# Constants, tile 1's h and two remainders of adjacency pieces move to GpSimd, with a new order up to tile 4

## The edit

GpSimd computes the scalar constants (C_IQ, C_SUP0, C_IQ2, C_W, C_SUP, C_OUT), which VectorE computed. It also makes h of tile 1 (h_i) from the relu'd tile and the lo parts of pieces 0 and 2. Tile 1's transposed h is bounded by VectorE (bound_hT(1)) instead of copied by ScalarE (copy_T(1)). TensorE does tile 1's transposes between the third and fourth matmul of support(0), and 16 warm-up matmuls instead of 20 after tile 0's. ScalarE splits piece 0 ahead of relu_sup(0). VectorE's order up to tile 4 is new. Left out below are declarations of semaphores.

```diff
@@ -51,7 +51,7 @@
     TURN = 8
     SLOTS = 4
-    WARM_SUMS, WARM_FIRST, WARM_T = 16, 4, (20, 0)
+    WARM_SUMS, WARM_FIRST, WARM_T = 16, 4, 16
     RAW = 7
     PARTS = 3
     RING = 4
...
@@ -245,16 +249,25 @@
         def wait_h(eng, j):
-            if j < EARLY:
-                eng.wait_ge(hq_ready, j + 1)
+            if j == 0:
+                eng.wait_ge(hq_ready, 1)
+            elif j == 1:
+                eng.wait_ge(h_by_pool, 1)
             else:
                 eng.wait_ge(h_ready, j - EARLY + 1)
         def wait_hT(eng, j):
-            if j < EARLY:
-                eng.wait_ge(hqT_ready, j + 1)
+            if j == 0:
+                eng.wait_ge(hqT_ready, 1)
             else:
-                eng.wait_ge(hqT_bounded, j - EARLY + 1)
+                eng.wait_ge(hqT_bounded, j)
+
+        def wait_lo_piece(eng, p):
+
+            if p in (0, 2):
+                eng.wait_ge(lo_by_pool, p // 2 + 1)
+            else:
+                eng.wait_ge(lo_piece, 1 if p == 1 else p - 1)
         def wait_hi(eng, k):
@@ -265,7 +278,9 @@
         def wait_lo(eng, k):
             if k <= GT:
-                eng.wait_ge(lo_piece, 4 * (k + 1))
+                wait_lo_piece(eng, 4 * k + 3)
+                if k == 0:
+                    eng.wait_ge(lo_by_pool, 2)
             else:
                 eng.wait_ge(lo_ready, k - GT)
@@ -469,9 +484,8 @@
             act.wait_ge(w_bias, 1)
             round_w(2)
             round_w(3)
-            copy_T(1)
+            split_piece(0)
             relu_sup(0)
-            split_piece(0)
             relu_sup(1)
             split_piece(1)
             round_h(2)
@@ -568,15 +582,44 @@
             def inverse_root(a, m):
                 nc.gpsimd.tensor_tensor(rs[:, a:a + m], ve[:, a:a + m], minus_half[:, 0:m], ALU.pow).then_inc(r_ready, 1)
+            def cc(i):
+                return cn[:, i:i + 1]
+
+            def scs(i):
+                return w_sb[:, 0, D + i:D + i + 1]
+
+            def lo_of_piece(p):
+                pool.wait_ge(hi_piece, p + 1)
+                cols = slice(p * PIECE, (p + 1) * PIECE)
+                nc.gpsimd.tensor_tensor(lo[:, 0, cols], raw[:, 0, cols], hi[:, 0, cols],
+                                        ALU.subtract).then_inc(lo_by_pool, 1)
+
+
+            pool.wait_ge(w_in[0], 16)
+            nc.gpsimd.tensor_scalar(cc(C_IQ), scs(S_AA), 1.0 / ACT_LEVELS, None, ALU.mult).then_inc(const_part, 1)
+            nc.gpsimd.tensor_scalar(cc(C_SUP0), scs(S_AA), 1.0 / WGT_LEVELS, scs(S_WA), ALU.mult,
+                                    ALU.mult).then_inc(const_part, 1)
+            pool.wait_ge(const_part, 1)
+            nc.gpsimd.tensor_tensor(cc(C_IQ2), cc(C_IQ), cc(C_IQ), ALU.mult).then_inc(consts_ready, 1)
             pool.wait_ge(half_ready, 1)
             mean_of_sum(0)
             var_of_squares(0)
             inverse_root(0, 1)
+
+            nc.gpsimd.tensor_scalar(cc(C_W), cc(C_RWA), WGT_LEVELS, None, ALU.mult).then_inc(consts_ready, 1)
+            pool.wait_ge(const_part, 2)
+            nc.gpsimd.tensor_tensor(cc(C_SUP), cc(C_SUP0), cc(C_RAA2), ALU.mult).then_inc(consts_ready, 1)
             mean_of_sum(1)
             pool.wait_ge(w_var, 1)
             nc.gpsimd.tensor_tensor(ws(W_ROOT), ws(W_VAR), minus_half[:, 0:1], ALU.pow).then_inc(w_root, 1)
             var_of_squares(1)
             inverse_root(1, 1)
+
+            pool.wait_ge(relu_ready, 2)
+            pool.wait_ge(r_ready, 2)
+            nc.gpsimd.tensor_scalar(h_i[:, 1, :], ring[:, 1, :], rs[:, 1:2], ACT_LEVELS, ALU.mult,
+                                    ALU.min).then_inc(h_by_pool, 1)
+            lo_of_piece(0)
             for n in range(EARLY + 1, FIRST + 1):
                 a, m = first_ln[n - 1]
                 centre(n, a, m)
@@ -585,6 +628,12 @@
                 pool.wait_ge(nm_ready, n)
                 pool.wait_ge(r_ready, n)
                 nc.gpsimd.tensor_tensor(nb[:, a:a + m], nm[:, a:a + m], rs[:, a:a + m], ALU.mult).then_inc(nb_ready, 1)
+                if n == EARLY + 1:
+                    lo_of_piece(2)
+            nc.gpsimd.tensor_tensor(cc(C_OUT0), cc(C_RSC), scs(S_SCALE), ALU.mult).then_inc(const_part, 1)
+            pool.wait_ge(const_part, 3)
+            nc.gpsimd.tensor_scalar(cc(C_OUT), cc(C_OUT0), 1.0 / ACT_LEVELS, scs(S_AA2), ALU.mult,
+                                    ALU.mult).then_inc(const_out, 1)
             for s in range(GT, T):
                 n = FIRST + 1 + s - GT
                 centre(n, *second_ln[s - GT])
@@ -736,16 +785,6 @@
                 dve.wait_ge(w_in[0], 16)
                 chain(nc.vector.reciprocal(cn[:, C_RSC:C_RAA2 + 1], w_sb[:, 0, D:D + 4]))
                 nc.vector.tensor_scalar(cc(C_QIN), cc(C_RAA), ACT_LEVELS, None, ALU.mult).then_inc(qin_ready, 1)
-                nc.vector.tensor_scalar(cc(C_IQ), scs(S_AA), 1.0 / ACT_LEVELS, None, ALU.mult)
-
-            def constants():
-                nc.vector.tensor_scalar(cc(C_W), cc(C_RWA), WGT_LEVELS, None, ALU.mult)
-                nc.vector.scalar_tensor_tensor(cc(C_SUP0), scs(S_AA), 1.0 / WGT_LEVELS, scs(S_WA), ALU.mult, ALU.mult)
-                nc.vector.tensor_tensor(cc(C_IQ2), cc(C_IQ), cc(C_IQ), ALU.mult)
-                chain(nc.vector.tensor_tensor(cc(C_OUT0), cc(C_RSC), scs(S_SCALE), ALU.mult))
-                nc.vector.tensor_tensor(cc(C_SUP), cc(C_SUP0), cc(C_RAA2), ALU.mult)
-                nc.vector.scalar_tensor_tensor(cc(C_OUT), cc(C_OUT0), 1.0 / ACT_LEVELS, scs(S_AA2), ALU.mult,
-                                               ALU.mult).then_inc(consts_ready, 1)
             def wait_x(t):
                 for n, (a, m) in enumerate(x_loads):
@@ -790,8 +829,9 @@
                 else:
                     dve.wait_ge(h_turned[j % 2], 16 * ((j - TURN) // 2 + 1))
                     turned = h_iT[:, j % 2, :, :].rearrange("p k i -> p (k i)")
-
-                dve.wait_ge(sup_in_psum, j - 1)
+                if j >= 2:
+
+                    dve.wait_ge(sup_in_psum, j - 1)
                 nc.vector.tensor_scalar(h_qT[:, j % 2, :], turned, 0.0, ACT_LEVELS, ALU.max, ALU.min).then_inc(hqT_bounded, 1)
             def quantise_sup(i):
@@ -847,7 +887,6 @@
             first_constants()
             chain(w_stats(1))
             nc.vector.bn_aggr(w_half[:, :], w_st[:, 0:KD // 2, :].rearrange("p k s -> p (k s)")).then_inc(w_sum, 1)
-            constants()
             w_stats(2)
             after = step(w_stats(3))
             dve.wait_ge(w_tot, 1)
@@ -868,30 +907,28 @@
             stats(2)
             dve.wait_ge(w_root, 1)
             dve.wait_ge(dve_chain, after)
-            dve.wait_ge(consts_ready, 1)
+            dve.wait_ge(consts_ready, 3)
             W = D * D
             chain(nc.vector.tensor_scalar(ws(W_SCALE), ws(W_ROOT), cc(C_W), ((W - 1.0) / W)**0.5, ALU.mult, ALU.mult))
             nc.vector.scalar_tensor_tensor(ws(W_BIAS), ws(W_SCALE), -1.0, ws(W_MEAN), ALU.mult, ALU.mult).then_inc(w_bias, 1)
             rounded = [round_w(k) for k in range(KD // 2)]
-            quantise_h(1)
             for k in range(KD // 2):
                 dve.wait_ge(dve_chain, rounded[k])
                 clip_w(k)
             for k in range(KD // 2, KD):
                 dve.wait_ge(w_rounded, k - KD // 2 + 1)
                 clip_w(k)
-            normalise(3, stats(3))
+            bound_hT(1)
+            last = stats(3)
             quantise_sup(0)
-            lo_of_piece(0)
+            normalise(3, last)
             quantise_sup(1)
+            lo_of_piece(1)
             wait_x(4)
             stats(4)
-            lo_of_piece(1)
-            last = stats(5)
+            normalise(4, stats(5))
             bound_hT(2)
-            normalise(4, last)
             bound_hT(3)
-            lo_of_piece(2)
             quantise_sup(2)
@@ -944,6 +981,7 @@
                     lo_of_piece(T + 2)
                     lo_of_piece(T + 3)
                     split_lo(GT + 1)
+            dve.wait_ge(const_out, 1)
             for s in range(GT, T + 1):
                 a, m = second_ln[s - GT]
                 sources = ([(t, acc[t % 8], slice(0, D)) for t in range(a, a + m)] if s < T else
@@ -997,19 +1035,20 @@
                                               h_i[:, j % SLOTS, k * P:(k + 1) * P].bitcast(BF16), ident[:, :])
                 ins.then_inc(hqT_in_psum, 1)
-            def support(j):
+            def support(j, ks=range(KD)):
                 wait_hT(pe, j)
                 if j == 0:
                     pe.wait_ge(w_var, 1)
                 if j >= 2:
                     pe.wait_ge(z_ready, j - 1)
-                for k in range(KD):
+                for k in ks:
                     if j == 0:
                         pe.wait_ge(wq_ready, k + 1)
                     ins = nc.tensor.matmul(ps_S[j % 2][:, :], h_qT[:, j % 2, k * P:(k + 1) * P], w_q[:, k, :],
                                            start=(k == 0), stop=(k == KD - 1))
-                ins.then_inc(sup_in_psum, 1)
```

(18 more changed lines are left out.)

## What the kernel has to compute

```python
def _L0_gnn_ref(input, adj, adj_scaling_factor, weight, wgt_alpha, act_alpha, act_alpha2):
    w_norm = (weight - mean) / std
    weight_q = _weight_quant(w_norm, wgt_alpha, 3)
    x = _act_quant(input, act_alpha, 4)
    support = jnp.matmul(x / act_delta, weight_q / wgt_delta)
    support = jax.nn.relu(support * act_delta * wgt_delta)
    support_q = _act_quant(support, act_alpha2, 4)
    output = jnp.matmul(adj / adj_scaling_factor, support_q / support_delta)
    return output * adj_scaling_factor * support_delta
h = jnp.maximum(_layernorm(x, axis=-1), 0.0)
x = x + _L0_gnn_ref(h, adj, ...)
h = jnp.maximum(_layernorm(x, axis=-1), 0.0)
x = x + _L1_gnn_ref(h, adj, ...)
return x
```

## Where the time went without the edit

| | before |
|---|---|
| time, median of 3 runs | 152.93 us (152.31 to 153.25) |
| the profiled execution's own time | 152.72 us |
| its span | 150.9 us |
| TensorE busy (matmul) | 137.2 us, 91% |
| VectorE busy | 108.8 us, 72% |
| ScalarE busy | 103.8 us, 69% |
| GpSimd busy | 33.2 us, 22% |
| mean granted TensorE clock | 0.995 |
| TensorE's share of the chain that ended last | 81% |

### Profiler output for the unedited kernel

The page is one execution under the profiler, slowest core; times in us unless marked ns, Lnnn a source line. Parts: engine busy times, 40 slices in busy tenths (PEclk is TensorE's granted clock), DMA queues, the critical chain, the costliest instruction groups (busy, mean ns, idle before and its releaser), DMA issues.

```text
span 150.9 us, 2112 instructions
## 1 busy us (share of the span) xinstructions
PE 137.2 (91%) x686; PEld 86.3 (57%) x686; DVE 108.8 (72%) x230; ACT 103.8 (69%) x154; POOL 33.2 (22%) x64
## 2 busy tenths in 40 slices
PE   0398999999999999999999999999999999999920
PEld 0384545556455555657574747575666657579920
DVE  0888887999866459996862696776968797765451
ACT  3578947688778679605964999999999788511000
POOL 2352144242230000016010201101010742711010
PEclk9999999999999999999999999999999999999997
DMA  5999999613131690260179899999111021011102
GB/s 150 320 411 418 401 398 415 276 37 70 35 76 35 178 413 0 26 256 0 17 249 416 235 378 369 367 356 354 45 72 69 0 74 69 0 69 69 69 9 72
DMA packets 11837, 27.44 MB, mean 182 GB/s; under 512 B 5040, under 2 KB 5296, under 8 KB 9776
## 3 DMA queue, kind: packets, MB, share of 16 engines
q1 hardware_dynamic: 11536, 26.88, 50.4%
q10 hardware_dynamic: 288, 0.39, 0.9%
HBM read 22.03 MB, written 4.19 MB: 174 GB/s over the span
## 4 chain that ended last, share of the span: by engine, by line
PE 81%; issue 5%; DMA 3%; DVE 3%; POOL 2%; ACT 1%; SPq 1%; POOLq 0%; DVEq 0%
PE acc L1048 27%; PE acc L1044 25%; PE acc L1028 9%; PE acc L1023 9%; PE acc L1010 8%; DMA w_sb<-weight 3%; PE acc L1056 2%; PE acc L996 2%; POOL rs L569 1%; SPq L308 1%; ACT h_i L431 1%; DVE ring L829 1%; DVE x_sb L953 1%; DVE st L756 0%; DVE w_st L834 0%
## 5 line engine op out<-in xcount | busy, mean ns | idle before, releaser
L1048 PE MATMUL acc<-sup,lo 128*128 128x512 f32 (+1 forms) x208 | 48.3, 384 | 0.0
L1044 PE MATMUL acc<-sup_h,hi 128*128 128x512 f16 (+1 forms) x208 | 43.7, 363 | 0.0
L1048 PEld LDWEIGHTS acc<-sup,lo 128*128 128x128 f32 x208 | 37.0, 188 | 7.9
L554 POOL TENSOR_SCALAR nm<-mv 128x1 f32<-128x1 f32 (+2 forms) x19 | 12.9, 676 | 99.1 <-DVE ve L766 78.6
L412 ACT ACTIVATE junk<-raw,below 128x2048 uint8<-128x2048 f32 x16 | 31.8, 1988 | 0.0
L1044 PEld LDWEIGHTS acc<-sup_h,hi 128*128 128x128 f16 x208 | 19.4, 98 | 21.4 <-issue 2.9
L811 DVE TENSOR_TENSOR lo<-raw,hi 128x2048 fp32r<-128x2048 f32 x11 | 25.2, 2288 | 7.5 <-ACT hi L404 7.5
L446 ACT ACTIVATE ring<-x_sb,nm 128x512 f32<-128x512 f32 x15 | 10.4, 715 | 20.4 <-POOL nm L554 17.1
L1028 PE MATMUL acc<-sup,lo 128*128 128x512 f32 x64 | 22.2, 453 | 0.1
L404 ACT ACTIVATE hi<-raw 128x2048 f16<-128x2048 f32 x11 | 20.9, 1896 | 0.0
L756 DVE BATCH_NORM_STATS2 st<-x_sb 128x6 f32<-128x512 f32 x29 | 19.5, 688 | 0.4
(11 more groups left out here) (76 smaller groups left out, 83.2 us busy)
## 6 DMA issues: line engine op xcount, KB each, us to landing
raw<-adj_t SPq DMA_DIRECT2D x16, 1024.0 KB, 6.6
out<-ring SPq DMA_DIRECT2D x15, 256.0 KB, 5.6
x_sb<-x SPq DMA_DIRECT2D x3, 1024.0 KB, 14.1
w_sb<-weight SPq DMA_DIRECT2D x4, 258.0 KB, 4.0
x_sb<-x SPq DMA_DIRECT2D x1, 512.0 KB, 6.1
x_sb<-x ACTq DMA_DIRECT2D x1, 256.0 KB, 3.7
x_sb<-x SPq DMA_DIRECT2D x1, 256.0 KB, 5.2
h_iT<-h_i SPq DMA_TRANSPOSE x8, 2.4
```

The lines of the kernel that those rows point to most:

```text
L1044: nc.tensor.matmul(bank[:, cols], part(hi, k % PARTS, j), sup_h[:, j, cols], start=(j == 0), stop=False)
L1048: ins = nc.tensor.matmul(bank[:, cols], part(lo, k % PARTS, j), sup[:, j, cols], start=False, stop=(j == T - 1))
```

## On the chip

Slower: a run takes 0.99% more time than it did.

The changed kernel takes 154.02 us (median of 9 runs, 153.83 to 155.03) against 152.72 us for the kernel before (9 runs). The ratio is 1.0099, with a 95% interval of 1.0074 to 1.0124: slower by 1.3 us.

The account below looks back on a forecast made before the run. TensorE was taken to bound the kernel, with only early idle time winnable: 0.9 us won, 0.3 us given back and 0.2 us won make about 0.8 us less, so 152.1 us, range 151.2 to 153.4 us.

Parts of the forecast that it names:

- TensorE sets the end, and only its idle time of about 1.6 us ahead of 25.85 us can be won: Whole kernel: TensorE, 81% of the chain, runs gapless from 25.85 to 137 us; only about 1.6 us earlier idle is winnable.
- The constants lie in VectorE's wait for the weight and are off every path: Start of the kernel: moving the scalar constants from VectorE to GpSimd takes them off no path, so wins nothing.
- 0.6 to 1.2 us for each pass of 128x512 on GpSimd: GpSimd's moved passes: estimate from a 128x128 pass of 0.29 us, putting tile 1's h near 12.5 us.
- 0.9 us won at the first aggregation: Between support and first aggregation: VectorE freed of tile 1's h, ScalarE's hi of piece 0 made earlier; 0.9 us won.
- 0.3 us given back at tile 2's transposes, 0.2 us won around tile 4: After the first aggregation: normalise(3) about 1 us later gives back 0.3 us; normalise(4) about 0.6 us earlier wins 0.2 us.
- The strongest way to the other side: GpSimd's 2 us passes hold support(0) and the first aggregation, giving 154.2 us; chance of slower by over 1%: 0.08.
- The predicted gain of 0.8 us: Whole kernel: the summed forecast of about 0.8 us less, all from TensorE's idle time ahead of 25.85 us.

## Review

### Why the prediction was wrong

**The main cause, outright.** The kernel is slower because GpSimd needs 2.74 us for the h of tile 1, which VectorE did in 0.48 us, and TensorE waits 1.32 us for it. With that one pass put back on VectorE the changed kernel took 152.83 us instead of 154.02 us; with that pass alone moved in the old kernel it took 155.50 us against 152.55 us.

**How the 1.1 us add up.** The parts are read from one profile of each kernel. Without the slow pass the first aggregation (the first hi x sup_h) comes 0.82 us earlier than before; the pass takes back 1.20 us; from the first aggregation to tile 4's transposes 0.75 us more go by than before. That makes 1.13 us, and the span grew by 1.1 us.

**"TensorE sets the end, and only its idle time of about 1.6 us ahead of 25.85 us can be won."** Right. The transposes of tile 5 come 1.1 us later than before and the span is 1.1 us longer; nothing behind them changed. What the prediction did not follow is that ahead of them the old chain already left TensorE, from 18.7 to 22.6 us, for the statistics and the h of tile 4 on VectorE, GpSimd and ScalarE.

**"The constants lie in VectorE's wait for the weight and are off every path."** This holds in some executions only. In the profile of the kernel before VectorE did not wait there: it went from the constants straight to the statistics of the weight's third part, at 6.52 us. With the constants on GpSimd these began between 5.92 and 6.08 us in four profiles, so the constants had cost about 0.5 us of that path, and after a wait, at 6.60 and 6.65 us, in two. In the kernel's time no gain is shown: with the constants alone moved it took 152.29 us against 152.45 us (ratio 0.9970 to 1.0031).

**"0.6 to 1.2 us for each pass of 128x512 on GpSimd."** This is the step that failed first and cost most. It was scaled from an affine select of 128x128 at 0.29 us. It holds for the remainder of a piece, a subtraction of two tensors (1.15 and 1.16 us), and not for tile 1's h, a multiplication by a per-partition factor with a minimum and an int16 result: 2.02 us with VectorE idle, 2.74 us beside VectorE's clips of the weight. The prediction so had h near 12.5 us; it came at 13.82 us. The Trainium skill, "GPSIMD Engine Reference", section 4.1 Engine selection, calls one-input work on GpSimd roughly line-rate; here the one-input pass took over four times VectorE's 0.48 us, and the measurement decides. The same section puts two-input work at about twice VectorE's time; the trace has 1.7 times, 1.15 us for the remainder where VectorE took 0.69 us.

**"0.9 us won at the first aggregation."** It started 0.38 us later (15.67 against 15.29 us), because of the slow pass. With h alone put back on VectorE it started at 14.47 us, 0.82 us earlier than before: near the predicted size, but by another way. 0.66 us of it is an earlier first support (12.04 against 12.70 us), which followed from statistics of the weight begun 0.60 us earlier, with the constants off VectorE, a gain that the prediction had put at nothing. From the first support to the first aggregation passed 2.43 us against 2.59 us, only 0.16 us less. The hi piece was no longer waited for, but tile 1's transposes, its bound on VectorE and the second support filled the time that this freed, since the first aggregation stands behind all three.

**"0.3 us given back at tile 2's transposes, 0.2 us won around tile 4."** This is the second step that failed: together 0.1 us given back, where 0.75 us were lost, 8.05 us instead of 7.30 us from the first aggregation to tile 4's transposes. At tile 2's transposes 0.17 us of them are gone (3.18 against 3.01 us), so the first term was a little too large, and the second has the wrong sign. VectorE's variance of tile 4 was no earlier than before (19.64 against 19.57 us), and the prediction did not follow the remainder of piece 2 on GpSimd's queue: it stands between that variance and the scale factor, waits there for ScalarE's hi, and so GpSimd took the variance up 1.66 us later (21.32 against 19.66 us). With this remainder put back on VectorE the stretch took 7.45 us, in two profiles, one with h on GpSimd and one with h put back too. (Where h was held back until VectorE was idle and the second support ran at half pace, the stretch took 7.49 us with the remainder on GpSimd, so the loss holds for the normal pace.) The kernel took 153.51 us, 0.51 us less than the changed one; that difference is not clear of noise, so this second cause rests on the traces.

**What was left to win.** With both passes put back the kernel took 152.39 us against 152.55 us (ratio 0.9946 to 1.0021). The predicted gain of 0.8 us lies at the very edge of this interval, though 0.82 us had been won by the first aggregation in the profile with h alone put back. Why so little of it is left in the median is not shown: the profile with both put back ran its first two supports slower and was one of the longer executions, and the weight's arrival differs by about 0.6 us between executions.

**"The strongest way to the other side: passes of 2 us, tile 1's h holds support(0), lo of piece 0 holds the first aggregation, 154.2 us."** The time, 154.02 us, and the first half came true: tile 1's h held the last matmul of the first support. The second half did not: lo of piece 0 took 1.15 us and was ready at 15.05 us, ahead of the first aggregation at 15.67 us, and the other loss came from the remainder of piece 2. So the nearness of 154.2 us is in part luck. The main mechanism had been seen and given too small a chance, for want of a row that priced a one-input pass of this width.

### What to carry to other kernels

An engine that is idle is not cheap: before a pass moves to it, find a row of the same operation, operand kinds and output type on that engine, and where there is none measure it by itself, since a scaled price was off by more than two here (2.74 us against at most 1.2 us). On an engine that works in order, ask of every long pass what small step stands behind it; a spare pass that waits for its own input holds a scale factor that others need. Where TensorE waits, look also at what a matmul takes behind the wait, since the pace can cost nearly as much as the wait: behind a wait of 2.07 us seven matmuls took 3.19 us, twice their usual time.

### What the runs showed of the hardware

**GpSimd and VectorE hold each other up.** Tile 1's h took 2.02 us with VectorE idle and 2.74 us beside its clips, and VectorE's fourth clip took 0.54 us beside that pass and 0.29 us ahead of it. The three clips before it, also beside the pass, were not slowed: 0.69 us together in both kernels. The plainest case is later in the changed kernel, a GpSimd operation of four elements in a row:

```profile
68.30 2.28 DVE L851 TENSOR_TENSOR lo<-raw,hi 128x2048 fp32r<-128x2048 f32 x1
...
68.48 2.21 POOL L568 TENSOR_SCALAR nm<-mv 128x4 f32<-128x4 f32 x1 [23.02 <-DVE ve L805]
```

It lasts 2.21 us, as long as VectorE's subtraction of two tensors runs, where the same operation on two elements, with no such subtraction beside it, took 0.23 us. The Trainium skill, "GPSIMD Engine Reference", section 8 Key points, says that the two engines share SBUF interfaces and collide when VectorE has two SBUF inputs or runs in a two-port mode; the trace agrees for the two inputs, with this 2.21 us.

**TensorE's pace after a wait.** When the wait for tile 1's h was 1.32 us (the changed kernel) the second support took 1.04 us. When it was 2.29 us, with h held back on GpSimd until VectorE's clips were done, it took 1.89 us, with a granted clock of 0.59 and 0.56. When it was 2.07 us, with the pass alone moved in the old kernel, seven matmuls took 3.19 us, though the granted clock column read 1.00; that column alone would have hidden it. A wait of 2 us is not needed for it: in the profile with both passes put back the first support, behind a wait of 0.70 us, took 1.44 us for three matmuls, where the kernel with h alone put back took 0.81 us behind a longer wait, 1.06 us. What decides it in one execution and not in another is left open. It may lengthen the changed kernel too: its three longest runs (154.36 to 155.03 us) have the lowest mean granted clocks, 0.982 and 0.983, where the others have 0.984 to 0.993; that their supports ran slow is not shown.
